# Which loads of x are divided, and where their last 8 rows go

## The edit

The divided pairs are now 2, 3, 4 and 5, where they were 2, 4, 6 and 7. Pairs 2 and 4 (LOW) are loaded as before: 120 rows, 8 rows, a small load of 9 rows. In pairs 3 and 5 (HIGH) the small load of 9 rows stands between the 120 rows and the 8 rows. Sizes, waits and the number of DMAs stay the same; the first small load has 5 rows and the last has 11, in both kernels.

```diff
-SKIPPED = 4
-PARTED = (2, 4, 6, 7)
-X_CUT = 120
 WORDS = 16
-SHIFT = SKIPPED + 1
-RETURN = 16 + SHIFT - (SKIPPED + ROWS - X_CUT)
-CUTS = (SHIFT,) + (RETURN,) * len(PARTED) + (16 - SHIFT,)
+FIRST_SHORT = 5
+LAST_SHORT = 11
+WHOLE = ((0, 128, 0),)
+
+LOW = ((0, 120, 0), (120, 128, 0), (0, 0, 9))
+HIGH = ((0, 120, 0), (120, 128, 9))
+
+PLAN = {2: LOW, 3: HIGH, 4: LOW, 5: HIGH, 6: WHOLE, 7: WHOLE}
...
-            load_words(CUTS[shifts], shifts)
-            for tile in range(X_BUFS, TILES, X_BATCH):
+            load_words(FIRST_SHORT)
+            for pair in PLAN:
...
-                for lo, hi in x_rows(tile // X_BATCH):
-                    nc.gpsimd.dma_start(x_sb[lo:hi, buf:buf + X_BATCH, 0:F * D],
-                                        x_rows_of[lo:hi, tile:tile + X_BATCH, :]).then_inc(
-                                            pair_loaded[buf // X_BATCH], 16)
-                if tile // X_BATCH in PARTED:
-                    shifts += 1
-                    load_words(CUTS[shifts], shifts)
-            load_words(CUTS[shifts + 1], shifts + 1)
+                for lo, hi, short in PLAN[pair]:
+                    if short:
+                        load_words(short)
+                    if hi > lo:
+                        nc.gpsimd.dma_start(x_sb[lo:hi, buf:buf + X_BATCH, 0:F * D],
+                                            x_rows_of[lo:hi, X_BATCH * pair:X_BATCH * (pair + 1), :]).then_inc(
+                                                pair_loaded[buf // X_BATCH], 16)
+            load_words(LAST_SHORT)
```

More of the change, by code:

```diff
@@ L25 @@
 X_GAP = 16
-SKIPPED = 4
-PARTED = (2, 4, 6, 7)
-X_CUT = 120
 WORDS = 16
-SHIFT = SKIPPED + 1
-RETURN = 16 + SHIFT - (SKIPPED + ROWS - X_CUT)
-CUTS = (SHIFT,) + (RETURN,) * len(PARTED) + (16 - SHIFT,)
+FIRST_SHORT = 5
[4 more added lines that the diff above has]
+PLAN = {2: LOW, 3: HIGH, 4: LOW, 5: HIGH, 6: WHOLE, 7: WHOLE}
+SHORTS = 2 + sum(short > 0 for plan in PLAN.values() for _, _, short in plan)
 HEAD = 17
@@ L76, with pair_dmas @@
 assert all(PLACE["turn", t, X_PARTS[0]] == t * TILE_FILLS for t in range(TILES + 1))
[L79 to L85, removed]
+def pair_dmas(pair):
+    return sum(hi > lo for lo, hi, _ in PLAN[pair])
+assert X_BUFS == 2 * X_BATCH and TILES == X_BATCH * (max(PLAN) + 1)
+assert all(sum(hi - lo for lo, hi, _ in plan) == ROWS for plan in PLAN.values())
 assert FILLS * FILL == PAIRS and CHUNK * STORES == TILES * PAIRS and CHUNK_FILLS * FILL == CHUNK
@@ L133, in bilinear_kernel @@
         ident = sbuf("ident", [ROWS, ROWS], fp32)
-        words = sbuf("words", [16, len(CUTS), X_BATCH, WORDS], fp32)
+        words = sbuf("words", [16, SHORTS, X_BATCH, WORDS], fp32)
         psum = ctx.enter_context(nc.psum_tensor("psum", [ROWS, SLOTS, FILL * D], fp32))
@@ L141, in bilinear_kernel @@
         pair_loaded = [sem(f"pair_loaded{b}") for b in range(X_BUFS // X_BATCH)]
-        words_loaded = [sem(f"words_loaded{n}") for n in range(len(CUTS))]
+        words_loaded = [sem(f"words_loaded{n}") for n in range(SHORTS)]
         x_head_loaded = sem("x_head_loaded")
@@ L281, in _ @@
                             pair = tile // X_BATCH
-                            dmas = sum(len(x_rows(p)) for p in range(2 + pair % 2, pair + 1, 2))
+                            dmas = sum(pair_dmas(p) for p in range(2 + pair % 2, pair + 1, 2))
                             act.wait_ge(pair_loaded[pair % 2], 16 * dmas)
@@ L320, in _, with load_words @@
                                     base=0, pattern=[[-1, ROWS]], channel_multiplier=1).then_inc(ident_ready, 1)
-            def load_words(rows, n):
-                nc.gpsimd.dma_start(words[0:rows, n, :, :], x_rows_of[0:rows, 0:X_BATCH, 0:WORDS]).then_inc(words_loaded[n], 16)
-            shifts = 0
-            load_words(CUTS[shifts], shifts)
-            for tile in range(X_BUFS, TILES, X_BATCH):
-                by_vector = PLACE["products", tile - X_BUFS + X_BATCH - 1, FILLS - 1]
-                pool.wait_ge(freed[by_vector % SLOTS], by_vector // SLOTS + 1)
-                buf = tile % X_BUFS
-                for lo, hi in x_rows(tile // X_BATCH):
-                    nc.gpsimd.dma_start(x_sb[lo:hi, buf:buf + X_BATCH, 0:F * D],
-                                        x_rows_of[lo:hi, tile:tile + X_BATCH, :]).then_inc(
-                                            pair_loaded[buf // X_BATCH], 16)
-                if tile // X_BATCH in PARTED:
-                    shifts += 1
-                    load_words(CUTS[shifts], shifts)
-            load_words(CUTS[shifts + 1], shifts + 1)
-            for n in range(len(CUTS)):
+            shorts = 0
+            def load_words(rows):
+                nonlocal shorts
+                nc.gpsimd.dma_start(words[0:rows, shorts, :, :], x_rows_of[0:rows, 0:X_BATCH, 0:WORDS]).then_inc(
+                    words_loaded[shorts], 16)
+                shorts += 1
+            load_words(FIRST_SHORT)
+            for pair in PLAN:
+                by_vector = PLACE["products", X_BATCH * pair - X_BUFS + X_BATCH - 1, FILLS - 1]
+                pool.wait_ge(freed[by_vector % SLOTS], by_vector // SLOTS + 1)
+                buf = X_BATCH * pair % X_BUFS
+                for lo, hi, short in PLAN[pair]:
[6 more added lines that the diff above has]
+            load_words(LAST_SHORT)
+            for n in range(SHORTS):
                 pool.wait_ge(words_loaded[n], 16)
```

## What the kernel has to compute

```python
B, F, D = (2048, 32, 64)                     # W: (496, 64, 64)
idx_i, idx_j = np.triu_indices(F, k=1)
vi = inputs[:, idx_i, :]
vj = inputs[:, idx_j, :]
vidots = jnp.einsum('bpd,pde->bpe', vi, W)
return vidots * vj                           # (2048, 496, 64), 260 MB
```

## Where the time went without the edit

| what | value |
|---|---|
| time, median of 3 (range) | 673.78 us (673.66 to 674.1) |
| profiled execution, its own time | 673.71 us |
| its span | 671.9 us |
| VectorE busy | 596.8 us (89%) |
| TensorE busy, matmuls | 580.1 us (86%) |
| moved by DMA | 285.14 MB, mean 424 GB/s |
| chain that ended last | DMA 52%, VectorE 42% |

### Profiler output for the unedited kernel

One profiled execution on the slowest core, in us unless ns is written; L12 is line 12 of the kernel. 1 busy time (PEld: TensorE's weight loads), 2 busy tenths in 40 slices (PEclk: granted clock), 3 DMA queues, 4 the chain that ended last, 5 costly groups with the idle time before them and its releaser, 6 DMA issues.

```text
span 671.9 us, 7778 instructions
## 1 busy us (share of the span) xinstructions
PE 580.1 (86%) x3144; PEld 320.0 (48%) x3144; DVE 596.8 (89%) x976; ACT 98.2 (15%) x97; POOL 10.9 (2%) x22
## 2 busy tenths in 40 slices
PE   5989997999969999799987989979998899999950
PEld 3544554545426454354544445444454545445430
DVE  2979997999969999799997999979998899999970
ACT  2111110111102111110111102011110111111000
POOL 0000010000000001000000001000010000000000
PEclk9999998899999999999998999989997899999995
DMA  9999999999999999999999999999999999999996
GB/s 367 423 435 428 423 430 426 439 429 428 434 428 432 435 437 413 424 436 434 431 413 438 434 431 427 416 435 430 429 421 425 430 425 429 437 435 434 429 435 291
DMA packets 12831, 285.14 MB, mean 424 GB/s; under 512 B 1680, under 2 KB 1680, under 8 KB 2192
## 3 DMA queue, kind: packets, MB, share of 16 engines
q1 hardware_dynamic: 10800, 272.37, 94.9%
q0 software_dynamic: 2016, 12.59, 4.5%
HBM read 24.91 MB, written 260.05 MB: 424 GB/s over the span
## 4 chain that ended last, share of the span: by engine, by line
DMA 52%; DVE 42%; PE 2%; issue 1%; ACT 0%; DVEq 0%
DMA y<-ring 51%; DVE ring L311 42%; PE psum L217 1%; PE psum L202 1%; DMA x_sb<-x 1%; ACT x_t L294 0%; ACT x_t L293 0%; ACT x_t L292 0%; DVEq L266 0%; DVEq L115 0%
## 5 line engine op out<-in xcount | busy, mean ns | idle before, releaser
L311 DVE TENSOR_TENSOR ring<-psum,x_sb 128x1024 f32<-128x1024 f32 (+15 forms) x976 | 596.8, 693 | 55.2 <-DMA y<-ring 41.2
L217 PE MATMUL psum<-w_sb,x_t 64*128 64x512 f32 (+7 forms) x2880 | 541.9, 497 | 55.4 <-DVE ring L311 39.9
L217 PEld LDWEIGHTS psum<-w_sb,x_t 64*128 64x128 f32 x2880 | 289.2, 190 | 288.2 <-DVE ring L311 221.6
L292 ACT COPY x_t<-psum 128x1024 f32<-128x1024 f32 x32 | 32.4, 1014 | 520.1 <-PE psum L202 520.1
L202 PE MATMUL psum<-ident,x_sb 128*128 128x128 f32 x264 | 39.0, 295 | 12.6 <-DVE ring L311 5.4
L202 PEld LDWEIGHTS psum<-ident,x_sb 128*128 128x128 f32 x264 | 30.8, 150 | 39.8 <-issue 29.1
L293 ACT COPY x_t<-psum 64x1024 f32<-64x1024 f32 x32 | 32.3, 1010 | 0.4
L294 ACT COPY x_t<-psum 64x1024 f32<-64x1024 f32 x32 | 32.2, 1005 | 0.4
L333 POOL DMA_DIRECT2D x_sb<-x x10 | 6.7, 675 | 485.4 <-DVE ring L311 485.4
L323 POOL DMA_DIRECT2D words<-x x6 | 3.5, 588 | 0.3 <-issue 0.3
L292 ACT ACT_TABLE_LOAD x1 | 1.3, 1283 | 0.9 <-PEq L354 0.9
## 6 DMA issues: line engine op xcount, KB each, us to landing
y<-ring SPq DMA_DIRECT2D x62, 4096.0 KB, 20.4
x_sb<-x POOLq DMA_DIRECT2D x4, 1920.0 KB, 29.7
w_sb<-w SPq DMA_DIRECT2D x4, 1024.0 KB, 11.6
x_sb<-x POOLq DMA_DIRECT2D x2, 2048.0 KB, 29.6
x_sb<-x SPq DMA_DIRECT2D x3, 1024.0 KB, 25.0
w_sb<-w SPq DMA_DIRECT2D x2, 1280.0 KB, 18.5
w_sb<-w SPq DMA_DIRECT2D x1, 768.0 KB, 6.7
x_sb<-x SPq DMA_DIRECT2D x1, 544.0 KB, 3.6
```

Source lines behind the costliest of these rows:

```text
L217: product = nc.tensor.matmul(in_psum(slot, lo, hi), x_t[rows, entry(LEFT[lo], h), :], w_sb[rows, col:col + (hi - lo) * D], start=True, sto ...
L292: nc.scalar.copy(x_t[:, same, :], turned)
L311: last = nc.vector.tensor_tensor(in_ring(place + lo % FILL, hi - lo), in_psum(n % SLOTS, lo, hi), right_factors(tile, lo, hi), ALU.mult)
```

## Forecast, written ahead of the run

The prediction took the DMA engines to bound the kernel where the change acts, with total work unchanged. It subtracted a mean gain of 0.4 us from 673.78 us, giving about 673.4 us, range 670.9 to 676.2 us.

## Timing with the edit

The edit hardly moved the run time (+0.32%).

The changed kernel takes 675.78 us (median of 8 runs, 675.18 to 676.49), the kernel before 673.88 us in the same runs. The ratio is 1.0032, with a 95% interval of 1.0023 to 1.0041: slower by 1.9 us.

A forecast was written before the change was run, and what follows sets the result against it.

The forecast's parts named there:

- That the DMA engines bound the kernel, and balance between them counts: Between first and last load of x: DMA engines fully busy at 427 to 429 GB/s; a store waits for the slowest engine.
- That the engine left out is the one with the least to spare: In the 120-row loads: engine 4, given 7 rows fewer per divided pair, must have the least to spare.
- That it keeps 17 us of relief, 28 rows of 0.61 us, so that only the time of it changes: In the divided pairs: engine 4 keeps its 28 rows (17 us) of relief, only earlier, at 0.61 us a row.
- That an engine can hold relief that comes early: In the store queue: an engine keeps about 10 us of queued work, so it can mostly hold early relief.
- The rival: Second half without relief: some early relief lost as idleness, engine 4 late, 676.6 us; slower by over 0.2% had chance 0.26.
- That engines 5 to 11 win 1.2 us each, engines 13 to 3 lose 1.2 us, and the late one is not touched: Last rows of divided pairs: engines 5 to 11 carry them twice, not four times, 1.2 us less; 13 to 3 get 1.2 more.
- The 0.4 us of mean gain: At the kernel's end: mean over which engine is slowest, up to 1.2 us won, nothing, or 1.2 us lost.

## Afterwards

### Why the prediction was wrong

The forecast was 673.4 us, 0.4 us less than before, from a reading in which one engine, left out of the 120-row loads, keeps all of its relief and only gets it earlier. Measured were 675.78 us, 1.9 us more than the kernel before in the same runs. The time lies within the range of 670.9 to 676.2 us, but on the side that was given a chance of 0.26.

**The main cause.** One of the 16 DMA engines, the late engine in what follows, decides when the last stores land, and the new plan relieves it by less. In the changed kernel it completes the last store 2.19 us after the next engine, against 1.08 us before, and the six loads of x cost it 21.60 us in place of 19.35 us. That it is one engine, and that dividing the loads holds it back from being far later, is shown by two runs: with no load divided the kernel took 683.3 us and the one engine ended 7.95 us behind the rest, and with the deal of rows turned so that another engine is left out it took 684.4 us. The two parts of the change cost about the same and add up: dividing the first four loads, with the last 8 rows placed as before, took 674.89 us (1.1 us more than the kernel before), and placing the last 8 rows by turns, with the old four loads divided, took 674.73 us (1.0 us more).

**That the DMA engines bound the kernel, and balance between them counts.** Right. The stretches show a DMA share of 1.00 or 1.01 before and after, and the loss is in the last engine: it completes 1.8 us later, the mean of the other fifteen 0.2 us later.

**That the engine left out is the one with the least to spare.** Right, as the two runs just told show. Its share of a store takes 9.98 us where the others need 9.68 us.

**That it keeps 17 us of relief, 28 rows of 0.61 us, so that only the time of it changes.** This step failed: it put the change in the late engine's own work at nothing, and in its completions that work grew by 2.25 us. The rows are as counted: in one load of the kernel before, seven engines have 18 packets of x, eight have 16, and 2 of the 256 are left for the late engine, 14 fewer than a whole load gives it, or 14 x 0.309 = 4.3 us. But dividing four loads is worth 9.5 us and not 17 us, 2.4 us each. The packets show where the rest goes. These are the times of the late engine's own store packets, in ns, while the last load of x is under way, divided in the kernel before and whole in the changed kernel (a dot is a packet of x, 309 ns):

```
before, 505.6 to 523 us:  1240 1407 1501 1471 1476 1475 1484 1440 1539 1438 1595 . 1226 .
after, 505.7 to 523 us:   1247 . 1253 . 1247 . 1218 . 1227 . 1219 . 1220 . 1247 . 1267 . 1247 . 1239 .
```

With no x of its own, the late engine is not faster while the others load theirs: ten packets take 1.407 to 1.595 us in place of about 1.24, so each step takes nearly as long as a store packet and an x packet together (1.213 + 0.309 = 1.52 us). Some 2.4 us of relief are lost in that one load, which costs the engine 3.23 us where the whole one costs 4.92 us. Two other divided loads of the kernel before show eight such packets each. Nor is this peculiar to the late engine. In the run that left out another engine, one of ordinary pace that was left out sent ten store packets of 1.46 to 1.61 us in a row during the first load, where it takes 1.213 us otherwise, while the late engine, with its full 16 packets of x, took 1.22 to 1.26 us. So that engine, too, got back less than the bytes say. What holds the packets up is not shown.

**That an engine can hold relief that comes early.** This step was not at fault. The rival, that some early relief is lost as idleness and the kernel ends at 676.6 us, had the direction and came closer to the measured 675.78 us than the forecast did, but by luck, as its mechanism is not what happened. In the kernels before and after, each next store was issued at least 1.8 us before the first engine was through with the one at hand, so none ran out of stores. And when the last four loads were divided, so that all relief came late, the kernel took 674.29 us, 0.7 us more than the kernel before and not less. What differs is how much a divided load saves, and that cannot be read from the number of rows: the late engine paid between 1.66 and 3.57 us for a divided load, least for the fifth of the six (pair 6) in three of the four runs that divide it, and 3.41 and 3.57 us for the fourth (pair 5) in two of the three that divide that. Against the run that divides the first four, dividing the fifth in place of the fourth brought 0.5 us back (674.14 us), too little to be sure of by its interval. Why a load saves more at one place than at another stays open.

**That engines 5 to 11 win 1.2 us each, engines 13 to 3 lose 1.2 us, and the late one is not touched.** The late one is touched. In the same load it paid 2.98 us with the small load ahead of the 8 rows and 2.65 and 2.89 us without; 3.02 against 2.30 to 2.89 us; 3.57 against 2.66 and 3.41 us; 3.47 against 2.27 and 3.23 us. It was always the higher one, though it has the same two packets of x. These are single executions, in which the same load placed the same way differed by up to 0.96 us, so they are a hint; the 1.0 us of the whole is measured. Nor need it act on the late engine alone: in the run that changed it alone, an engine of ordinary pace ended only 0.79 us before the late one and 2.0 us after all the rest.

**The 0.4 us of mean gain.** It rested on a last engine that might be one of those that win. It was the late engine, 1.08 us behind all others already before the change, so what the others won could not show.

### What to carry to other kernels

Where stores are bound by 16 engines, look at which engine completes last, and by how much, before moving bytes from one to another: an average over the engines hides one that is late. Don't price relief by the bytes taken away. Leave it out entirely once and divide the difference by its parts: here 9.5 us for four loads where the bytes said 17 us. A hand-tuned plan of such loads holds differences of 1 us that no count of rows predicts, so a variant that looks more even by count has to be timed.

### What the runs showed of the hardware

One DMA engine of the core is slower than the other fifteen, by 0.30 us in 9.68 us, up to the end of VectorE's work: its packets of 32 KB took 1.23 to 1.29 us until then and 1.213 us after it. It was as slow more than 100 us after the last packet of a GpSimd DMA. What slows it is not shown. While the other engines carried a load issued by GpSimd in which it had almost no part, its packets took 1.41 to 1.60 us; while it had its full part of such a load, 1.22 to 1.27 us. An engine of ordinary pace that had almost no part of such a load took 1.46 to 1.61 us for ten packets as well. I had expected an engine without x to run at its own pace.

An 8 KB packet of x took 0.309 us and a 32 KB packet of a store 1.213 us, and an engine that had both took them by turns, so a whole load of 16 packets cost an engine 4.9 us, the sum of its packets.
